# Value-output weight products once a head, spread by DMA, and a reordered opening

## The edit

The value-output product of a head is made once, in one quarter of the partitions, instead of four times; one ScalarE copy takes all eight to `wvo_once`, and sixteen DMAs on SyncE's queue copy them to the four quarters of `wvo`. Projection of head 0 waits for these DMAs. The opening has nine dummies instead of twelve, the last of them into `ctx_ps`. The fourth key product moves ahead of piece 3, the query weight product ahead of piece 5, the query biases ahead of piece 7 and into another bank, and ScalarE's copies of keys and queries follow a new order. Pieces 14 and 15 stand between the scores of step 1.

```diff
-    WARM_START, WARM_NORM = 12, 11
+    WARM_START, WARM_NORM = 9, 11
...
+        wvo_once = sb("wvo_once", [P, HEADS // VG, D])
...
+        WVO_ALL = 16 * VG * VG
...
-        u_out = bank(1)[:, 0:TILES]
+        u_out = bank(0)[:, 0:TILES]
...
# SyncE
             shift_row(1)
+            sp.wait_ge(wvo_ok, 1)
+            for h in range(VG):
+                for q in range(VG):
+                    sp.dma_start(wvo[q * R:(q + 1) * R, h:HEADS:VG, :], wvo_once[h * R:(h + 1) * R, :, :]).then_inc(wvo_in, 16)
...
# ScalarE
             keys_hi(2)
+            keys_hi(3)
             keys_f(1)
-            keys_hi(3)
...
             keys_f(2)
+            keys_f(3)
             queries(1)
-            keys_f(3)
-            def output_weights(n):
-                act.wait_ge(wvo_ps, n + 1)
-                nc.scalar.copy(wvo[:, n * HEADS // 2:(n + 1) * HEADS // 2, :],
-                               ctx_ps[:, :].rearrange("p (h d) -> p h d", h=HEADS // 2)).then_inc(wvo_ok, 1)
+            def output_weights():
+                act.wait_ge(wvo_ps, 1)
+                nc.scalar.copy(wvo_once[:, :, :], ctx_ps[:, 0:HEADS // VG * D].rearrange("p (h d) -> p h d", d=D)).then_inc(wvo_ok, 1)
...
             shift_row(0)
-            output_weights(0)
+            output_weights()
...
                     queries(2)
-                    output_weights(1)
...
# VectorE, before it writes into wvo
-                    dve.wait_ge(wvo_ok, 2)
+                    dve.wait_ge(wvo_in, WVO_ALL)
...
# TensorE
-            warm(bank(4), WARM_START)
+            warm(bank(4), WARM_START - 1)
+            warm(ctx_ps[:, :], 1)
...
-            def output_weights(n, heads):
-                for h in heads:
-                    hd = n * HEADS // 2 + h
-                    for q in range(VG):
-                        last = nc.tensor.matmul(ctx_ps[q * R:(q + 1) * R, h * D:(h + 1) * D], uv_sb[:, hd, :], wo_sb[:, hd, :],
-                                                start=True, stop=True, skip_group_check=True)
-                if h == HEADS // 2 - 1:
-                    last.then_inc(wvo_ps, 1)
+            def output_weights():
+                for hd in range(HEADS):
+                    q, h = hd % VG, hd // VG
+                    last = nc.tensor.matmul(ctx_ps[q * R:(q + 1) * R, h * D:(h + 1) * D], uv_sb[:, hd, :], wo_sb[:, hd, :],
+                                            start=True, stop=True, skip_group_check=True)
+                last.then_inc(wvo_ps, 1)
...
             def project_context(hd):
                 pe.wait_ge(ctx_ok, hd + 1)
+                if hd == 0:
+                    pe.wait_ge(wvo_in, WVO_ALL)
...
             piece(2)
+            keys(3)
             piece(3)
-            keys(3)
             piece(4)
-            piece(5)
...             # wait for the query weights' load, then their product
             last.then_inc(wq_ps, 1)
+            piece(5)
             piece(6)
+            pe.wait_ge(wq_ok, WQ_ALL)
+            query_biases()
             piece(7)
-            pe.wait_ge(wq_ok, WQ_ALL)
-            pe.wait_ge(kf_ok, 2)
-            query_biases()
             pe.wait_ge(qlo_ok, 1)
             pe.wait_ge(wqr_ok, WQR_ALL)
             queries(1)
             pe.wait_ge(in_vw, 16)
-            output_weights(0, range(HEADS // 2))
+            output_weights()
...
             queries(2)
             piece(early[5])
-            pe.wait_ge(wvo_ok, 1)
-            output_weights(1, range(HEADS // 4))
-            piece(early[6])
-            output_weights(1, range(HEADS // 4, HEADS // 2))
-            piece(early[7])
             pe.wait_ge(vals_ok, 1)
             scores(1, 0)
+            piece(early[6])
             scores(1, 1)
+            piece(early[7])
...
                 if g == 1:
-                    pe.wait_ge(wvo_ok, 2)
+                    pe.wait_ge(wvo_ok, 1)
                     output_bias()
```

More of the change, by code:

```diff
@@ L181, in attention_ffn @@
         wqr_ok, qhi_late = sem("wqr_ok"), sem("qhi_late")
-        wvo_ps, wvo_ok = sem("wvo_ps"), sem("wvo_ok")
+        wvo_ps, wvo_ok, wvo_in = sem("wvo_ps"), sem("wvo_ok"), sem("wvo_in")
         resid_ok = sem("resid_ok")
```

## The computation

```python
c_q, c_kv = h @ W_DQ + b_DQ, h @ W_DKV + b_DKV          # 32 wide each
q = concat(c_q @ W_UQ + b_UQ, c_q @ W_QR + b_QR)        # 8 heads, 128 + 32
k = concat(c_kv @ W_UK + b_UK, h @ W_KR + b_KR)
v = c_kv @ W_UV + b_UV
o = softmax(q @ k.T / sqrt(160)) @ v
x = layernorm(h + o @ W_O + b_O)
x = layernorm(x + (silu(x @ Wg.T) * (x @ Wu.T)) @ Wd.T)  # integer weights / 127
```

## Where the time went without the edit

| | before |
|---|---|
| median of 3 runs | 105.68 us (105.66 to 105.70) |
| the profiled execution | 105.79 us, span of its slowest core 104.0 us |
| TensorE / VectorE / ScalarE / GpSimd busy | 96.8 / 68.2 / 55.1 / 74.0 us |
| chain that ended last | PE 84%, issue 6%, DVE 5%, ACT 1%, POOL 1% |
| L683, value-output products, on the chain | 1.01, 0.57 and 0.57 us |
| L653, dummies | 23 in 7.9 us, of them 12 in 5.30 us at the start |
| L481, maxima on VectorE | 64, 689 ns each |
| SyncE's issues of one DMA in the opening | 0.40 to 0.95 us |
| granted TensorE clock, 0 to 36 us | 1.00 |

### Profiler output for the unedited kernel

How to read it: one execution, slowest core, us unless ns; L and a number is a source line. 1 busy time by engine, 2 the same in 40 slices (tenths; PEclk the granted TensorE clock), 3 DMA queues, 4 the chain that set the end, 5 groups by cost and what they waited for, 6 DMA issues and landing times.

```text
span 104.0 us, 2323 instructions; the slowest of 8 cores (102.5 to 104.0 us)
## 1 busy us (share of the span) xinstructions
PE 96.8 (93%) x864; PEld 70.8 (68%) x864; DVE 68.2 (66%) x159; ACT 55.1 (53%) x83; POOL 74.0 (71%) x88
## 2 busy tenths in 40 slices
PE   5999999999999999999999999999999999996920
PEld 2324366847996798699599779859967958462910
DVE  4202986878899599699869959959960021774552
ACT  2325875344587297567358629634736837712400
POOL 3125747948799989979998998998999999302020
PEclk9999999999999999999999999999999999999997
DMA  2989700110000000010000000001000000000001
GB/s 41 233 252 292 292 32 0 37 34 0 0 0 6 0 0 9 0 1 3 3 1 7 0 0 0 0 6 1 0 6 1 0 0 0 0 6 0 0 3 50
DMA packets 5983, 3.43 MB, mean 33 GB/s; under 512 B 4273, under 2 KB 5139, under 8 KB 5972
## 3 DMA queue, kind: packets, MB, share of 16 engines
q1 hardware_dynamic: 5640, 2.92, 11.9%
q10 hardware_dynamic: 332, 0.36, 1.2%
HBM read 2.90 MB, written 0.13 MB: 29 GB/s over the span
## 4 chain that ended last, share of the span: by engine, by line
PE 84%; issue 6%; DVE 5%; ACT 1%; POOLq 1%; POOL 1%; DVEq 0%
PE mscore L725 16%; PE ctx_ps L771 15%; PE score L761 15%; PE score L762 14%; PE mscore L653 5%; PE misc L843 3%; PE score L661 3%; DVE mx_part L481 3%; PE ctx_ps L810 2%; PE misc L668 2%; PE ctx_ps L683 2%; PE score L675 1%; ACT p_f L441 1%; PE ctx_ps L816 1%; POOLq L79 1%
## 5 line engine op out<-in xcount | busy, mean ns | idle before, releaser
L481 DVE TENSOR_REDUCE mx_part<-mscore 128x1 f32<-128x512 f32 x64 | 43.2, 689 | 9.8 <-PE mscore L725 8.4
L344 POOL TENSOR_TENSOR p_half<-p_f 128x512 f32<-128x512 f32 x30 | 38.8, 1294 | 3.1 <-ACT p_f L441 3.0
L441 ACT ACTIVATE p_f<-score 128x1024 f32<-128x1024 f32 x32 | 32.6, 1026 | 15.4 <-PE score L762 15.4
L761 PE MATMUL score<-q_hl,k_hi 128*128 128x256 f32 x128 | 33.3, 284 | 0.3 <-ACT p_f L441 0.3
L762 PE MATMUL score<-q_hm,k_lo 65*128 65x256 f32 x128 | 33.2, 284 | 0.0
L725 PE MATMUL mscore<-k_hi,q_hh 128*128 128x512 f32 x64 | 27.5, 434 | 0.3
L762 PEld LDWEIGHTS score<-q_hm,k_lo 65*128 65x128 f32 x128 | 24.3, 190 | 2.1
L761 PEld LDWEIGHTS score<-q_hl,k_hi 128*128 128x128 f32 x128 | 24.4, 191 | 1.2 <-issue 1.2
L353 POOL TENSOR_TENSOR p_fold<-p_half 128x256 f32<-128x256 f32 x30 | 22.3, 743 | 2.4
L771 PE MATMUL ctx_ps<-p_f,vals 128*32 128x256 f32 x224 | 16.5, 382 | 0.0
L725 PEld LDWEIGHTS mscore<-k_hi,q_hh 128*128 128x128 f32 x64 | 12.1, 189 | 5.6 <-issue 5.2
(11 more groups left out here) (115 smaller groups left out, 95.5 us busy)
## 6 DMA issues: line engine op xcount, KB each, us to landing
xT_sb<-in_xT SPq DMA_DIRECT2D x3, 256.0 KB, 6.4
vw_sb<-in_vw SPq DMA_DIRECT2D x1, 708.0 KB, 9.3
wint<-in_ffw SPq DMA_DIRECT2D x1, 576.0 KB, 10.2
xT_sb<-in_xT ACTq DMA_DIRECT2D x1, 256.0 KB, 4.1
qwr_sb<-in_qwr SPq DMA_DIRECT2D x1, 231.0 KB, 7.0
q_hm<-shift SPq DMA_DIRECT2D x14, 0.5 KB, 2.1
den<-ctx_sb SPq DMA_DIRECT2D x14, 0.5 KB, 2.0
latw_sb<-in_latw SPq DMA_DIRECT2D x1, 130.5 KB, 3.9
```

The source lines that it names most:

```text
L344: nc.gpsimd.tensor_tensor(p_half[g % 4][:, :], p_f[g % NP][:, 0:2 * T], p_f[g % NP][:, 2 * T:4 * T], ALU.add).then_inc(half_ok, 1)
L441: nc.scalar.activation(p_f[g % NP][:, :], score[g % 2][:, :], ACT.Exp, scale=SCALE).then_inc(pf_ok, 1)
L481: nc.vector.reduce_max(mx_part[:, hd * TT + t, c:c + 1], bank(4 + n % 2), AX.X).then_inc(piece_max, 1)
L761: nc.tensor.matmul(o, k_hi2[:, kt], q_hl[:, head_cols(hd)], start=True, stop=False)
```

## Expected

The prediction took TensorE to bound the kernel from 1.06 us until the last head; cuts of 1.0, 0.8 and 1.0 us sum to 2.8 us, giving 102.9 us, 8 in 10 between 101.9 and 104.5.

## Measured

The kernel now needs 8.9% more time.

| | before | after |
|---|---|---|
| median | 105.67 us (105.62 to 105.70, 4 runs) | 115.08 us (114.67 to 115.45, 4 runs) |
| ratio, 95% interval | | 1.0886 (1.0828 to 1.0944) |
| the profiled execution, span of its slowest core | 105.79 us, 104.0 us | 114.67 us, 112.9 us |
| PE share of the chain that ended last | 84% | 67% |
| DVE waits for the maxima's pieces | 8.4 us | 16.5 us |

The change made the kernel 9.4 us slower; 2.8 us faster was forecast. Some executions show a lower clock than others of the same kernel, and ratios are taken from the faster kind alone (here two of the four runs after). Two lines of the page after name the places: the granted clock in 40 slices of 2.8 us, and the chain that ended last.

A forecast was written before the change was run, and what follows sets the result against it.

The forecast's parts named there:

- three cuts on TensorE's path: Opening dummies and start, stretch before the first row product, later product groups: 1.0, 0.8 and 1.0 us, together 2.8 us.
- close, but enough: Sixteen DMAs, 0.4 to 1 us each on their queue, end about 37 us at worst; result needed about 37.8 shifted.
- A cut in the opening should move everything behind it: TensorE's chain from 1.06 us to the last head: opening cuts move all later work, unless another engine cannot follow.
- The way to slower that was named: Opening: nine dummies leave TensorE at low rate, roughly 8 us of products double, partly hidden, 106.5 us; slower 0.05.
- earlier start: Start of the opening: nine dummies instead of twelve end 1.3 us earlier, next products follow at low rate; counted 1.0 us.
- VectorE's wait, fewer products before the first row: Before first row product: halved weight products and moved key copy free up to 1.04 us; 0.8 counted, biases may hold piece 7.
- later product groups gone: Two later groups of 16 products, 0.57 us each, disappear, 1.14 us; VectorE's maxima then stand closer, so 1.0 us counted.

## Review

### Why the prediction was wrong

The forecast was 102.9 us (101.9 to 104.5), from three cuts on TensorE's path worth 2.8 us; the kernel took 115.08 us.

**The main cause.** The kernel became slower by two losses that the forecast put at nothing: sixteen new DMAs held up a row that TensorE waits for, and TensorE's clock fell to half in the opening when work that filled a wait was removed. They cost 6.0 and 4.9 us, on top of a gain of about 1.5 us. With the sixteen DMAs split (seven ahead of the shift row of head 1, nine behind it) so that no shift row waits behind all of them, the time fell from 115.08 to 109.12 us. With the value-output products issued twice besides, so that TensorE has 32 instructions where the change left 16 and an idle wait, it fell to 104.2 us (median of the five runs without a fall of the clock; 105.04 for all ten), against 105.7 before.

**The queue was judged from the wrong end.** The prediction asked when the result of the DMAs is first needed, at 40.59 us, and found their time close, but enough. It did not ask what stands behind them. An issue takes 0.585 us or more and sixteen take 10.56 us, so the two DMAs of the shift row of head 2 were issued at 40.91 and 41.5 us, and the second landed 2.1 us after its issue. (A shift row is the row that shifts a head's scores by their maxima; no score of the head can be finished without it.) TensorE idled 2.49 us, and then ran to 50.4 us at 1.2 GHz instead of 2.4. By estimate those 6.7 us at half rate are worth 3.4 us; with the wait that makes 5.9, and issuing the DMAs in another order gave 6.0. The Trainium skill's page "DMA: Bandwidth & Descriptors", section "Issuing engines are not separate DMA queues", calls the time to initiate a DMA usually small relative to the DMA itself. Here one is 0.585 us against 1.9 us to landing, but sixteen in one queue outlast everything they stand in front of; the measurement decides.

**"A cut in the opening should move everything behind it" assumed the clock.** Work that only filled a wait looked free to remove. The products removed in the opening filled TensorE's wait for VectorE's shifts, which is 0.44 us without them, ahead of the first row product. Without them the granted clock fell from 1.00 to 0.50 between 14.4 and 16.9 us, on seven of eight cores in the profiled run, and stayed there for 13 us or more. On one of the seven it fell at 14.4 us, as the products begin, so not for want of them; the others fell at 15.1 us or later. Products issued again at the same place, at no cost in time, cut the falls from 22 of 32 cores to 6 of 80 (the DMAs being split in both). These two kernels ran on different chips; the kernel with twelve dummies, on the chip of the second, lost the clock on 19 of 32, so the chip does not explain it. Eight dummies over the whole opening, with the DMAs split, cut them to none of 80. The new order with the old products made 7 of 80 fall, where the kernel before had none, so it takes a small part in it. The Trainium skill's page "TensorE: Matmul & The Clock Gate", section "Part 1: The HAM clock gate", says that the low rate is the default and that activity releases it. The second drop, behind an idle wait of 2.49 us, agrees; for the first, what agrees is that added products prevent it, as the profile shows no idle wait over 0.45 us there. The runs do not settle how much of the effect is the missing products and how much the idle wait, since issuing them twice mends both. Nor do they settle why some cores of a launch fall and others do not, though the last section has an order in it.

**The way to slower that was named was another one.** It said that nine dummies might leave TensorE at its low rate from the start, at 106.5 us. On the slowest cores the dummies took 0.44 to 0.45 us each in both kernels, nine or twelve, and the first key product took 1.13 us in both. On four other cores of the change it took 1.25 to 1.38 us, where all eight cores before took 1.12 or 1.13: the rate rose a little later there, which cost 0.25 us at most. The clock fell later, from full rate.

**The terms of the sum**, seen on the slowest core before (104.0 us) and on a core that kept its clock with the DMAs split (101.4 us), the first term over all cores:

| term | forecast | measured |
|---|---|---|
| earlier start | 1.0 | 0.6 to 0.8 (the first key product starts at 6.59 us before, and at 5.94, 5.74 and 5.82 in the change, with the DMAs split, and with the products issued twice besides) |
| VectorE's wait, fewer products before the first row | 0.8 | 0.1 (first key product to first row product: 10.08 us before, 9.97 after) |
| later product groups gone | 1.0 | 1.2 (first row product to the queries of head 3: 10.18 and 8.95 us) |
| given back in the shift row of head 1 and after it | 0 | -0.4 (from there to the first context: 4.72 and 5.16 us) |
| sum | 2.8 | 1.5 to 1.7; the runs show 1.5 |

The second term, put at 0.8 us for VectorE's wait and the products ahead of the first row product, was mis-sized. TensorE did get the 0.52 us ahead of the first row product (0.66 us from the shifts to it before, 0.14 after). But the eight maxima on VectorE take 5.99 us instead of 5.58. The fourth key product, 0.86 us, now holds piece 3 as it held piece 4 (VectorE waits 0.40 us, 0.38 before; the prediction names a fifth key product, but there are four, and the wait is for the fifth piece), and the biases, 0.54 us, hold piece 7 (0.28 us more). The prediction saw the second of these and still counted 0.8. The fourth term, which the prediction did not have, is mostly head 1's shift row: with the products cut TensorE arrives before it. On the core of 101.4 us with the split issue order the row is issued at 23.84 us, right behind the shifts it carries, and lands at 26.50, where TensorE's score product starts; from this piece to the next TensorE needs 1.05 us instead of 0.72. The row was the next limit behind TensorE.

**What held:** where the opening keeps its clock, the gain passes through every head to the end. On two such cores, one of before and one with the split issue order, the time from the first projection to the end is 63.6 and 63.6 us.

### What to carry to other kernels

Before putting a batch of DMAs on a queue, multiply the issue time by their number and list what is issued behind them and when that is needed; an interval that is long enough for the batch's own consumer says nothing of those. Where an engine waits on others anyway, work that fills the wait costs nothing and can be what keeps TensorE at 2.4 GHz, so removing it needs a look at the granted clock of every core. The slowest core is the time, so a fall on one core in eight is paid in full.

### What was not expected of the hardware

- Cores of one launch, with the same program, took the opening at different rates: 101.4 to 107.2 us in one execution. The clock fell to half in a stretch in which the profile shows TensorE idle for 0.45 us at most at a time. One order shows in the three profiled runs with 16 products and no dummies in the later opening (the change; the DMAs split; twelve dummies at the start besides). Where the first pair of weight products still took 0.28 to 0.32 us, the clock fell later on all 11 cores; where it took 0.25 us, on 2 of 13. Where 32 products stood in that place, with the new opening alone or with the products issued twice, none of eight such late cores fell. That is an order seen in the traces; no run tests it as a cause.
- A cast on VectorE from SBUF to SBUF takes 0.27 us, but 1.4 us where GpSimd's addition of 1.28 us began 0.01 us ahead of it; on another core with starts as close, the cast took 0.28 and the addition 1.44. The Trainium skill's page "SBUF — State Buffer", section "SBUF: two separate sides", describes a port pair that GpSimd and certain VectorE operations share as an exclusive lock for a whole instruction; the trace agrees in size, as the cast ends 0.15 us after the addition. The slow cast struck one core in eight of the kernel before, six with the new opening alone, seven with the split DMAs and the eight dummies, five with twelve dummies at the start, and none with the products issued twice; no run was made to take it away.
